# Attention and feed-forward kernel: unit loops of TensorE and VectorE written out, the turning and weighting of each group's products moved to later steps

### What does this kernel compute?

```python
# per group attention, cut to what matters: x is (8, 512, 128), 16 heads of 8, 16 channels
Q, K, V = proj(Wq, bq), proj(Wk, bk), proj(Wv, bv)          # (B, H, S, D)
def wl_step(acc, wl):                                        # scanned over the 16 channels
    cpm, iw = wl                                             # cos(phase) per head, one weight
    m = cpm[None, :, None, None]
    scores = jnp.einsum('bhqd,bhkd->bhqk', Q * m, K * m) * SCALE
    scores = scores * jnp.cos(KERR * scores * scores)
    attn = jax.nn.softmax(scores, axis=-1)
    out = jnp.einsum('bhqk,bhkd->bhqd', attn, V)
    return acc + out * iw, None
combined = acc / 16
attn_out = jnp.einsum('bse,ef->bsf', combined, Wo) + bo
x = layernorm(x + attn_out)
# feed-forward: shared path for all rows, 256 rows also through the best of 8 experts
sh = _ln(silu(x @ sw1.T + sb1) * (x @ sw2.T + sb2), s_ln_g, s_ln_b)
shared_out = sh @ sw3.T + sb3
...
x = layernorm(x + final_out)
```

### What was edited?

The loops over pairs of units become plain code for 32 units on TensorE and VectorE (ScalarE and GpSimd keep their loops). Turning and weighting of the products of channels 0 to 11 move from steps 3, 6, 9 and 12 to steps 4, 7, 10 and 13, ahead of the work for the next unit in a step; those of a unit's last two banks move to steps 0 and 1 of the next unit, and for the last unit they stand behind the loop. The steps of the pieces and of two feed-forward stages change. The scores of a 33rd unit, which TensorE and VectorE prepared before in the last unit, are no longer prepared. In the diff the unchanged lines inside the re-indented functions are cut.

```diff
@@ -51,10 +51,13 @@
 K_EXP2 = tuple(c * float(np.exp(LN_K)) for c in EXP2[:5])
 PART_LINKS = (0, 2, 3, 4, 5, 6)
 
-PIECE_STEPS = {0: (0, 0, 2), 2: (0, 2, 3), 3: (0, 3, 4), 4: (0, 4, 5),
-               5: (1, 0, 1), 7: (1, 1, 3), 8: (1, 3, 4), 10: (1, 4, 5),
+PIECE_STEPS = {0: (0, 0, 1), 2: (0, 1, 2), 3: (0, 2, 4), 4: (0, 4, 5),
+               6: (1, 0, 1), 7: (1, 1, 3), 8: (1, 3, 4), 9: (1, 4, 5),
                11: (2, 0, 1), 12: (2, 1, 3), 13: (2, 3, 5)}
-PRODUCT_STEPS = {6: 0, 12: 1, 15: 2}
+PRODUCT_STEPS = {6: 0, 11: 1, 15: 2}
+
+
+TURN_STEPS = {0: (1, 4), 1: (1, 5), 4: (0, 0), 7: (0, 1), 10: (0, 2), 13: (0, 3)}
...
-FF_STEPS = {12: 1, 13: 2, 15: 3, 16: 4, 23: 5, 27: 5.5, 28: 6, 29: 7}
+FF_STEPS = {12: 1, 13: 2, 15: 3, 16: 4, 23: 5, 26: 5.5, 28: 6, 30: 7}
...
-                sp.wait_ge(s["proj_done"], UNITS + 1)
+                sp.wait_ge(s["proj_done"], UNITS)
...
-            scale = c2_last[:, bass.ds(h, 1)]
+            scale = c2_last[:, h:h + 1]
...
@@ TensorE @@
-                for g in range(NG):
-                    with pe.Fori(g * H // 2, (g + 1) * H // 2) as i:
-                        for p in range(2):
-                            u = i * 2 + p
-                            def turn_products(wg):
-                                n1 = u * NWG + (wg + 1)
-                                pe.wait_ge(s["o_copied"], n1 + 2)
-                                pe.wait_ge(s["norm_done"], n1)
-                                for qt in range(T):
-                                    last = nc.tensor.transpose(psum[:, 6, qt * P:(qt + 1) * P],
-                                                               o_sb[:, wg % 2, qt * P:(qt + 1) * P], ident[:])
-                                last.then_inc(s["ot_done"], 1)
-                            for w in range(W):
-                                if w in PRODUCT_STEPS:
-                                    piece_pe(pe, PRODUCT_STEPS[w], u, p)
-                                pe.wait_ge(s["exp_done"], u * W + (w + 1))
-                                if w in FIRST_OF:
-                                    wg = FIRST_OF[w]
-                                    pe.wait_ge(s["o_copied"], u * NWG + (wg + 1))
...
-                                last.then_inc(s["pv_done"], 1)
-                                prep_pe(pe, w, u + 1, 1 - p, 1 if g == 1 else (i * 2 + p + 1) // H)
-                                if g == 1 and p * W + w in FF_STEPS:
-                                    stage = FF_STEPS[p * W + w]
-                                    if stage == 1:
-                                        pe.wait_ge(s["cs_ready"], i - H // 2 + 1)
-                                    if stage in (1, 6):
-                                        pe.wait_ge(s["st_copied"], (u + 1) * T + T)
-                                    ff_pe(pe, stage, loop_chunk, i - H // 2, ff_bank, comb_chunk)
-                                if w in FIRST_OF and w > 0:
-                                    turn_products(wg - 1)
-                            turn_products(NWG - 1)
+                for u in range(UNITS):
+                    g, p, k = u // H, u % 2, (u - H) // 2
+                    def turn_products(v, wg):
+                        n1 = v * NWG + (wg + 1)
+                        pe.wait_ge(s["o_copied"], n1 + 2)
+                        pe.wait_ge(s["norm_done"], n1)
...
+                        last.then_inc(s["ot_done"], 1)
+                    for w in range(W):
...
+                        pe.wait_ge(s["exp_done"], u * W + (w + 1))
+                        if w in FIRST_OF:
+                            wg = FIRST_OF[w]
+                            pe.wait_ge(s["o_copied"], u * NWG + (wg + 1))
...
+                        last.then_inc(s["pv_done"], 1)
+                        if w in TURN_STEPS and u >= TURN_STEPS[w][0]:
+                            turn_products(u - TURN_STEPS[w][0], TURN_STEPS[w][1])
+                        if u + 1 < UNITS:
+                            prep_pe(pe, w, u + 1, 1 - p, (u + 1) // H)
+                        if g == 1 and p * W + w in FF_STEPS:
+                            stage = FF_STEPS[p * W + w]
+                            if stage == 1:
+                                pe.wait_ge(s["cs_ready"], k + 1)
+                            if stage in (1, 6):
+                                pe.wait_ge(s["st_copied"], min(u + 1, UNITS - 1) * T + T)
+                            ff_pe(pe, stage, loop_chunk, k, ff_bank, comb_chunk)
+                turn_products(UNITS - 1, NWG - 2)
+                turn_products(UNITS - 1, NWG - 1)
...
@@ VectorE @@
-                for g in range(NG):
-                    with dve.Fori(g * H // 2, (g + 1) * H // 2) as i:
-                        link = Linked(dve, s["chain"], (i - H // 2) * CHUNK_LINKS)
-                        for p in range(2):
-                            u = i * 2 + p
-                            def weigh(wg):
...
-                                n1 = u * NWG + (wg + 1)
...
-                            for w in range(W):
-                                if w in PIECE_STEPS:
-                                    piece, part0, part1 = PIECE_STEPS[w]
-                                    for part in range(part0, part1):
-                                        piece_dve(dve, piece, part, u, p, u - g * H)
-                                if w in LAST_OF:
-                                    wg = LAST_OF[w]
-                                    dve.wait_ge(s["pv_done"], u * W + (w + 4))
-                                    nc.vector.tensor_copy(o_sb[:, wg % 2, :], products_of(wg)).then_inc(s["o_copied"], 1)
-                                prep_dve(dve, w, u + 1, 1 - p)
-                                if w in FIRST_OF and w > 0:
-                                    weigh(FIRST_OF[w] - 1)
-                                m = p * W + w
-                                if g == 1 and m in FF_STEPS:
-                                    ff_dve(dve, FF_STEPS[m], loop_chunk, i - H // 2, ff_bank, link)
-                            weigh(NWG - 1)
...
+                for u in range(UNITS):
+                    g, p, k = u // H, u % 2, (u - H) // 2
+                    if p == 0:
+                        link = Linked(dve, s["chain"], k * CHUNK_LINKS)
+                    def weigh(v, wg):
...
+                        n1 = v * NWG + (wg + 1)
...
+                        nc.vector.reciprocal(rz, ot[:, :, :, D]).then_inc(s["rz_done"], 1)
...
+                        nc.vector.tensor_tensor(rz, rz, iw[:, w0:w0 + n].rearrange("p (o r) -> p o r", o=1)
...
+                        dve.wait_ge(s["rz_done"], n1 * 2)
+                        dst = (weighted if wg else summed)[:, 0:n, :]
+                        dve.wait_ge(s["sum_done"], v * NWG + max(wg, 1))
+                        nc.vector.tensor_tensor(
+                            dst.rearrange("p r (j d) -> p j r d", d=D), ot[:, :, :, 0:D],
...
+                            ALU.mult).then_inc(s["norm_done"], 1)
+                        if wg:
+                            dve.wait_ge(s["norm_done"], n1 + 1)
+                            nc.vector.tensor_tensor(summed[:, 0:n, :], summed[:, 0:n, :], dst, ALU.add) \
+                                .then_inc(s["sum_done"], 1)
+                        if wg == NWG - 1:
+                            vg, h = v // H, v % H
+                            dve.wait_ge(s["sum_done"], v * NWG + NWG)
                             nc.vector.tensor_tensor(weighted[:, 0, :], summed[:, 0, :], summed[:, 1, :], ALU.add) \
                                 .then_inc(s["sum_done"], 1)
-                            dve.wait_ge(s["sum_done"], u * NWG + (NWG + 1))
+                            dve.wait_ge(s["sum_done"], v * NWG + (NWG + 1))
                             nc.vector.tensor_tensor(
-                                comb[:, bass.ds(g * GT, GT), bass.ds((u - g * H) * D, D)].rearrange("p (b t) e -> p t b e", b=NB),
+                                comb[:, vg * GT:(vg + 1) * GT, h * D:(h + 1) * D].rearrange("p (b t) e -> p t b e", b=NB),
                                 weighted[:, 0, :].rearrange("p (t b d) -> p t b d", t=T, b=NB),
                                 summed[:, 2, :].rearrange("p (t b d) -> p t b d", t=T, b=NB), ALU.add) \
                                 .then_inc(s["comb_done"], 1)
-                            dve.wait_ge(s["comb_done"], u + 1)
-                        if g == 1:
-                            assert link.n == CHUNK_LINKS, (link.n, CHUNK_LINKS)
+                            dve.wait_ge(s["comb_done"], v + 1)
+                    for w in range(W):
+                        if w in PIECE_STEPS:
+                            piece, part0, part1 = PIECE_STEPS[w]
+                            for part in range(part0, part1):
+                                piece_dve(dve, piece, part, u, p, u - g * H)
+                        if w in LAST_OF:
+                            wg = LAST_OF[w]
```

(78 more changed lines are left out.)

### What did one profiled run look like?

How to read it: one execution, slowest core, us unless ns; L and a number is a source line. 1 busy time by engine, 2 the same in 40 slices (tenths; PEclk the granted TensorE clock), 3 DMA queues, 4 the chain that set the end, 5 groups by cost and what they waited for, 6 DMA issues and landing times.

```text
span 3618.2 us, 49360 instructions
## 1 busy us (share of the span) xinstructions
PE 2562.4 (71%) x19639; PEld 757.6 (21%) x19639; DVE 2983.9 (82%) x3412; ACT 3421.4 (95%) x635; POOL 64.3 (2%) x206
## 2 busy tenths in 40 slices
PE   5677777766767777777676776777777777777773
PEld 2122222211212222221121222222222222222222
DVE  7788788788778878878888888888888888888887
ACT  6999999999999999999999999999999999999971
POOL 0000000000000000000000000000000000000001
PEclk7998989899999888999999998988989898898986
DMA  1000000000000000000000000000000000000000
GB/s 47 1 1 1 1 1 1 1 1 1 1 1 1 1 1 1 1 14 1 1 2 4 1 2 4 2 4 2 1 4 2 4 2 4 2 2 4 2 28 27
DMA packets 19213, 16.57 MB, mean 5 GB/s; under 512 B 4178, under 2 KB 16867, under 8 KB 18723
## 3 DMA queue, kind: packets, MB, share of 16 engines
q1 hardware_dynamic: 18130, 12.54, 1.2%
q10 hardware_dynamic: 720, 0.34, 0.0%
q0 software_dynamic: 128, 0.26, 0.0%
HBM read 7.76 MB, written 5.37 MB: 4 GB/s over the span
## 4 chain that ended last, share of the span: by engine, by line
ACT 56%; issue 31%; ACTq 4%; PE 4%; DVE 2%; DMA 0%; POOL 0%; DVEq 0%; POOLq 0%
ACT probs L604 55%; ACTq L595 4%; PE psum L1203 3%; ACT probs_last L600 2%; ACTq L603 0%; DVE probs L846 0%; DVE x_p L674 0%; DVE probs L1109 0%; ACT probs L621 0%; PE psum L822 0%; PE psum L834 0%; PE psum L812 0%; DMA out_dram<-probs 0%; PE psum L817 0%; DVE probs L1022 0%
## 5 line engine op out<-in xcount | busy, mean ns | idle before, releaser
L604 ACT ACTIVATE probs<-s_t 128x8192 f32<-128x8192 f32 x480 | 3328.8, 7025 | 64.6 <-PE psum L1203 63.1
L1203 PE MATMUL psum<-probs,v_pad 128*27 128x512 f32 x15360 | 2016.6, 673 | 819.3 <-ACT probs L604 774.9
L1203 PEld LDWEIGHTS psum<-probs,v_pad 128*27 128x27 f32 x15360 | 485.9, 116 | 2139.7 <-issue 1224.5
L674 DVE SCALAR_TENSOR_TENSOR x_p<-x_p,x_y 128x2048 f32<-128x2048 f32 x288 | 658.9, 2288 | 5.5
L794 DVE COPY s_t<-psum 128x2048 f32<-128x2048 f32 x130 | 297.2, 2286 | 103.1 <-PE psum L752 103.0
L773 DVE TENSOR_REDUCE m_pad<-psum 128x4 f32<-128x2048 f32 x132 | 301.6, 2286 | 26.8 <-PE psum L732 25.5
L1399 DVE COPY o_sb<-psum 128x512 f32<-128x512 f32 x192 | 131.6, 690 | 138.3 <-PE psum L1203 126.3
L679 DVE SCALAR_TENSOR_TENSOR x_y<-s_t,c_last,x_2k 128x2048 f32<-128x2048 f32 x96 | 225.8, 2352 | 3.4
L691 DVE SCALAR_TENSOR_TENSOR x_p<-x_p,x_2k 128x2048 f32<-128x2048 f32 x96 | 220.0, 2292 | 3.3
L684 DVE SCALAR_TENSOR_TENSOR x_p<-x_y 128x2048 f32<-128x2048 f32 x96 | 219.5, 2286 | 0.0
L1187 PE MATMUL psum<-ident,o_sb 128*128 128x128 f32 x768 | 129.6, 294 | 73.4 <-DVE weighted L1381 47.9
(11 more groups left out here) (251 smaller groups left out, 1124.9 us busy)
## 6 DMA issues: line engine op xcount, KB each, us to landing
x_next_dram<-x_p SPq DMA_DIRECT2D x1, 1024.0 KB, 3.8
x_group<-x_next_dram SPq DMA_DIRECT2D x1, 1024.0 KB, 4.8
loop_memory<-in_L_attn_x_dram SPq DMA_DIRECT2D x8, 128.0 KB, 2.1
x_dram<-loop_memory SPq DMA_DIRECT2D x8, 128.0 KB, 1.8
out_dram<-loop_memory SPq DMA_DIRECT2D x8, 128.0 KB, 1.8
x_dram<-probs SPq DMA_DIRECT2D x2, 512.0 KB, 3.6
out_dram<-probs SPq DMA_DIRECT2D x2, 512.0 KB, 3.6
s_t<-in_L_ffn_ew_dram SPq DMA_DIRECT2D x3, 256.0 KB
```

What stands on the lines that cost most here:

```text
L604: nc.scalar.activation(probs[:, (p + w) % 2, :], s_t[:, p, :], ACT.Exp, scale=scales[w % 2]).then_inc(s["exp_done"], 1)
L674: link(nc.vector.scalar_tensor_tensor(out=x_p[:], in0=x_p[:], scalar=c, in1=x_y[:], op0=ALU.add, op1=ALU.mult))
L1203: last = nc.tensor.matmul(products_of(wg)[L * b:L * b + SLOTS * A, :], v_pad[:, p, b * T + kt, c0:c0 + SLOTS * A], probs[:, (p + w) % 2, a ...
```

### What were the times without the change?

| what | value |
|---|---|
| median of three runs | 3622.48 us |
| profiled execution: its time, its span | 3620.03 us, 3618.2 us |
| TensorE matmul, weight load, busy | 2562.4 us (71%), 757.6 us (21%) |
| VectorE busy | 2983.9 us (82%) |
| ScalarE busy | 3421.4 us (95%) |
| exponentials of a whole channel (L604) | 480, mean 7025 ns, 3328.8 us in all |
| instructions executed; moved by DMA queue 8, kind instruction | 49360; 185 packets, 3.03 MB |
| ScalarE idle ahead of its exponential at 493.71 us, in the first eight passes | 3.32 us |
| last quarter exponential (L600) starts | 3499.43 us |
| last write of `comb` (L1412) starts | 3515.68 us |

### Did it help?

The kernel now needs 1.7% less time.

The kernel after takes 3559.91 us (median of four runs, 3557.47 to 3560.46) beside 3621.22 us for the kernel before on the same chip: a ratio of 0.9828, with a 95% interval of 0.9811 to 0.9845. The profiled execution has a span of 3558.2 us, 60.0 us less than before.

What follows compares the result with a forecast made beforehand. The prediction took ScalarE, 95% busy, to set the pace. It summed 3622.5 - 63 (waits for TensorE's products) + 3 (waits that may stay) = about 3562 us, and predicted 3561 us, range 3553 to 3582 us.

Steps and rivals of the forecast that it cites:

- The main cause: Third exponential of a unit at pass ends: nearly all 63 us of ScalarE's waits for TensorE's products should go.
- the two causes: At pass ends: TensorE's in-order drain (two bank copies, two turns, a weighting) and 2.84 us of back-edge issue; exponential 6.89 us late.
- 15 waits to 15 boundaries: Between the sixteen loop passes: one ScalarE wait per boundary, 4.2 us each on average, 7.3 at most.
- The 3.3 us it gave for the first eight passes: ScalarE's wait at step 2 after a pass end: 3.32 us in the first eight passes, against 6.89 us later.
- The 3 us that would stay: Late pieces or feed-forward stages on VectorE may leave ScalarE a wait here and there, 3 us in all.
- Start and end: At the end, two moved weightings cost about 1 us; the missing 33rd preparation and loop exit give back about as much.
- The way to the other side: TensorE's unbroken instruction stream waits for fetches inside steps, say 3 us in each of 32 units: about 3660 us; slower: 0.04.
- VectorE's load: In the shorter pass: busy 187.1 us, estimated 200 us with gaps, so it fits; ScalarE busy 211.8 of 218.7.

### Why was the prediction right?

**The main cause.** ScalarE sets the pace, and 63.1 us of its idle time were waits for TensorE's products, in the third exponential of a unit. The prediction said that nearly all of it goes because the new unit's products no longer stand behind the drain of the old unit's last two banks (copy, turn, weight, turn) and behind a loop's back edge. That is what happened: the waits fell to 3.0 us, the gap between the old unit's last and the new unit's first products from 9.8 to about 1 us, and the time from 3621.2 to 3559.9 us (ratio 0.9828, interval 0.9811 to 0.9845). The forecast was 3561 us.

**Which of the two causes.** The prediction took them together; the runs split them. The main cause is the order of TensorE's work. With the new order and the new steps kept in hardware loops (two passes of sixteen written out) the kernel took 3564.1 us beside 3624.8 before, a ratio of 0.9834, and no wait at any back edge. With the loops written out and the old order it took 3581.9 us (0.9886), with 23.8 us of waits left; with everything new except that the last two banks are drained at the unit's end, 3582.2 us (0.9884). So writing out alone gives 39 of the 60 us of waits, and the order with the new steps gives nearly all (6.0 us of waits left in loops); they are two ways to win back the same slack, not two gains that add up. In the first half of the work the drain was short enough for either to remove the waits (13.8 us in seven); in the second half (48.6 us in seven) a feed-forward stage lengthens it, writing out leaves 22.8 us of them, and only the order removes them.

**What the prediction left out.** It credited the moved turns and the missing back edge, and treated the new steps of the feed-forward stages as a possible source of small waits. In fact one of them, the last feed-forward stage moved from step 29 to step 30 of the 32 steps of a pair of units, is a condition of the gain. The bank of channels 12 to 14 is the bank that the next unit writes first, so its copy has to be out before the new products, wherever the turns stand. With the last feed-forward stage at step 29, ahead of that copy, the kernel took 3569.5 us beside 3621.3 (13.2 us of waits, TensorE waiting 4.1 us seven times for the copy); with the old steps of the pieces as well, 3579.9 us beside 3624.8 (25.1 us). So the two causes that the prediction named take away only 38 of the 63 us of waits without this step, not nearly all, and its claim that the products could start as soon as their exponential ends held at the late unit ends only because the change also moved that stage. The forecast did not see this condition, and in so far its closeness is luck. With the old steps of everything but that stage, at step 30, it took 3557.6 us beside 3621.3, a ratio of 0.9820: the new steps of the pieces added nothing that can be measured.

**A count that was wrong.** The prediction matched 15 waits to 15 boundaries between passes. Only 14 of the boundaries had one: one wait of 0.8 us belonged to the first unit, and the boundary between the two loops had none. The 3.3 us it gave for the first eight passes was the largest of seven waits between 0.8 and 3.3 us. The total was read from the trace, so the sum did not suffer.

**The 3 us that would stay.** The size was right by luck, as the cause was another. The prediction put 3 us down to late pieces or feed-forward stages; it is a single event. GpSimd waits for the attention result of unit 15 before it stages the next weights, the change moved that result into the next unit, and TensorE's projections then waited 3.05 us, and ScalarE 3.0 us in all. With the last two banks drained at the unit's end, and so with that result written before unit 16, ScalarE had no wait there.

**Start and end.** The prediction had the missing preparation of a 33rd unit pay for the later weightings at the end, about 1 us each. It did not: the part from the last quarter exponential to the end grew from 118.8 to 119.8 us, and the start by 0.7 us. Between the two, 1.5 us more were gained than the waits, which the prediction did not have; about 1.2 of them come from exponentials that need not wait, each of which overlaps the one before by about 0.09 us. These terms nearly cancel.

**The way to the other side.** A stream of plain instructions starved by its fetches did not come: no wait of TensorE's products in the loop is put down to issue in the kernel after (40.0 us in 13 before), and the instruction queue moved 2.57 MB instead of 3.03. With the loops written out and nothing else changed it moved 2.56 MB, so the loops had indeed moved more than plain code does. VectorE's load fitted the shorter pass: 186.1 us busy in 211.5 us (2600.9 to 2812.4 us of the kernel after).

### What carries over to other kernels?

When an engine works in order and feeds the one that sets the pace, put the work that the pace-setter needs next ahead of the clean-up of what is finished, and check that no buffer of the clean-up is the one that the next work writes: here the bank's copy had to be early while its turning could be late. Before loops are written out, try the new order inside them; a back edge of about 3 us costs nothing where the pace-setting engine has that much work in hand. And when a change moves several schedule entries, put them back one at a time, since one entry may carry the gain and the rest nothing.

### What did the runs show of the hardware?

A taken back edge on TensorE left about 3 us before the next matmul in the kernel before, on average 3.1; written out, none was left. The row of the kernel before ("issue" is time in which the engine waited for nothing that the profile shows):

```profile
PE psum L1203 <- issue: 40.0, 13, 3.6
```

The Trainium skill, page "Runtime: NRT & Kernel Launch", section "Instruction fetch mechanics", says that a taken branch to code outside the window being held breaks the sequential prefetch and costs a fetch, and counts this as a reason for unrolling. The trace agrees on the stall, and the transfers point the same way: written out, with nothing else changed, the kernel moved 156 instruction packets in queue 8 instead of 185. No view shows a single fetch ending a stall. The kernel in loops with the new order (3564.1 us beside 3624.8) shows that the stall need not cost time. In that kernel the stall also looked smaller: TensorE's products were held by issue for 5.1 us in five waits in all, VectorE's for 14.0 us in seven, and part of it may be hidden behind the exponential that TensorE was waiting for anyway.

A second thing that the runs show is a cost that the prediction had not counted: granted clock. The windows of the kernel before and of the kernel after around the end of an odd unit (us of the stretch, then busy us of PE, PEld, DVE, ACT and POOL, then the granted clock, as a share of full speed, and the DMA columns) read:

```profile
2633.00:2651.00 18.00, 10.41 (x76) 3.65 (x76) 13.25 (x28) 11.11 (x3) 1.87 (x7) 0.72 0.06 18
```

```profile
2600.00:2614.00 14.00, 10.43 (x92) 3.33 (x96) 10.13 (x27) 14.00 (x3) 2.87 (x7) 1.00 0.07 20
```

Before, TensorE had been mostly idle for some 10 us when the new products came, the clock stood at its lower level (1.2 GHz) for part of the stretch (0.72 on average), and the 32 products that ScalarE waited for took about 5.2 us (2642.83 to the exponential's start at 2647.99); in the kernel after the clock was full (2.4 GHz) and 32 took 3.64 us. By this estimate the drain cost about 1.5 us more than its own length, at the worst moment. The Trainium skill, page "TensorE: Matmul & The Clock Gate", Part 1, "What's actually happening", says that the gate passes half the pulses after idle time and all of them after sustained work; the two windows agree with it. No run here took the clock away by itself, so its share of the 6.9 us is worked out and not isolated.

Inside the kernel before, however, the same work was done at several granted clocks. The seven waits at pass ends of the first half are of three sizes, and they follow the clock of the 20 us ahead of each: 0.8 to 0.9 us of wait at 0.89 to 0.91, 2.4 us at 0.83 (twice), 3.3 and 3.0 us at 0.74. One of each, the ends at 278.84, 707.74 and 493.71 us:

```profile
258.84:278.84 20.00, 13.77 (x104) 4.00 (x100) 15.26 (x19) 19.08 (x4) 0.96 (x5) 0.89 0.01 2
687.74:707.74 20.00, 13.48 (x96) 3.86 (x96) 14.00 (x18) 17.56 (x4) 0.96 (x5) 0.83 0.01 2
473.71:493.71 20.00, 13.89 (x92) 4.05 (x96) 13.13 (x17) 16.69 (x4) 1.12 (x5) 0.74 0.01 2
```

At the last of these the products of step 14, in front of the drain, took 5.33 us, where the first had 3.64. The waits in the kernel with that one stage at step 29 go the same way: 2.7 us at 0.74 and 0.5 us at 0.83. So a good part of the unevenness goes with TensorE's clock in front of and behind the drain. That the clock alone makes it is not shown, since the stall at the back edge was also up to 0.5 us longer at the slow ends (3.35 to 3.58 us beside 3.10 to 3.24), and in the kernel with the stage at step 29 the products also began about 1.5 us later against ScalarE. Over a late pass of two units the granted clock rose from 0.88 to 0.94 with the change.
